# Expert tiles added straight into the result, with the shared network ahead of the expert loop

### What is the reference?

```python
scores = softmax(xt @ router_w + router_b) + router_bias      # 2048 x 16
# the best 2 of 4 expert groups, and of those the best K = 2 experts a token
gate = zeros(T, E).at[arange(T)[:, None], idx].add(vals)
for each expert e:                                            # INTER = 128
    h = silu(xt @ w1 + b1) * (xt @ w2 + b2)
    y = y + gate[:, e, None] * (h @ w3 + b3)
z = silu(xt @ sw1 + sb1) * (xt @ sw2 + sb2) @ sw3 + sb3       # hidden 256
return x + (y + z).reshape(shape)
```

### What does the change do?

The up and down products of groups 2 and 3 move ahead of the loop, and their up products also take three fp32r passes; ScalarE and GpSimd split the x of these groups too, into the buffers of groups 0 and 1. The sum of x, shared result and expert bias is stored to the output ahead of the loop. Each token's two gates are stored behind its row of `xt_rows`, so a gathered row is 514 wide; VectorE picks the gate of a slot and multiplies the hidden row by it. The scatter adds into the output (unused slots go to 128 spare rows behind it). A scatter waits for all before it when its tile begins a new expert, as do the first ones and the last. The read-back and the additions after the loop are gone. The scratch for GpSimd's descriptors is set to 8192.

```diff
@@ shared network (TensorE) @@
-                        if g < EARLY:
-                            for n_product, (a, b) in enumerate(PRODUCTS):
...
-                        else:
-                            last = mm(psum[:, bank + w, :], sw12[:, w, c, cols], xT[:, g, c, :],
-                                      start=(c == 0), stop=(c == C - 1))
...
+                        for n_product, (a, b) in enumerate(PRODUCTS):
+                            last = mm(psum[:, bank + w, :], w12_split[:, a, w, c, cols],
+                                      x_split[:, g % EARLY, b, c, :],
+                                      start=(c == 0 and n_product == 0),
+                                      stop=(c == C - 1 and n_product == len(PRODUCTS) - 1))
+                last.then_inc(up_done, 1)
...
             shared_up(1, 1)
-            gates_transposed()
-            shared_down(0)
-            shared_down(1, [0])
+            gates_transposed(range(2))
+            pe.wait_ge(split_ready, FIRST_SPLITS + GT)
+            shared_up(2, 0)
+            gates_transposed(range(2, NG))
+            shared_up(2, 1)
+            pe.wait_ge(split_ready, SPLITS)
+            shared_up(3, 0)
...
             last.then_inc(dispatch_done, 1)
-            shared_down(1, range(1, GT - 1))
+            shared_up(3, 1)
+            for g in range(NG):
+                shared_down(g, range(GT) if g < NG - 1 else range(GT - 1))
...
             last_expert = expert_of(tiles - 1)
-            pe.wait_ge(xgT_ready, tiles + 2)
-            shared_up(2, 0, between={(0, 1): lambda: hidden_transposed(1, tiles),
-                                     (0, 2): lambda: down(1, last_expert, tiles, tiles_less_2)})
-            shared_up(2, 1)
-            shared_up(3, 0)
-            shared_up(3, 1)
-            pe.wait_ge(y_ready, tiles)
-            shared_down(2)
-            shared_down(3)
+            hidden_transposed(1, tiles)
+            down(1, last_expert, tiles, tiles_less_2)
@@ scatter (GpSimd) @@
             def scatter_rows(rows_of, slot):
                 nc.gpsimd.indirect_dma_start(
-                    out=y_dram[:, :],
+                    out=out[:, :],
                     out_offset=bass.IndirectOffsetOnAxis(ap=rows_of.bitcast(U32), axis=0),
-                    in_=y_sb[:, slot, :], in_offset=None, bounds_check=ASSIGN - 1, oob_is_err=False,
+                    in_=y_sb[:, slot, :], in_offset=None, compute_op=ALU.add,
                 ).then_inc(scattered[slot], 16)
 
             def gather_ahead(i):
-                pool.wait_ge(xgT_done, i + 3)
+                pool.wait_ge(xgT_ready, i + 3)
                 gather(i + 6)
 
             def scatter(i):
+                if i == 0:
+                    for h in range(2):
+                        pool.wait_ge(out_stored[h], 16 * (NT // 2))
+                elif i <= RING:
+                    pool.wait_ge(scattered[(i - 1) % RING], 16 * ((i - 1) // RING + 1))
+                else:
+                    new = pool.value_load(new_expert[0:1, i:i + 1], min_val=0, max_val=16)
+                    for k in range(i - 1, max(i - RING, RING - 1), -1):
+                        hold(scattered[k % RING], new + 16 * (k // RING))
                 pool.wait_ge(y_ready, i + 1)
                 scatter_rows(to_row[:, i:i + 1], i % RING)
...
+            hold(scattered[2], count_of(pool, N_SCATTERED + 2))
+            hold(scattered[0], count_of(pool, N_SCATTERED))
+            hold(scattered[3], count_of(pool, N_SCATTERED + 3))
+            hold(scattered[1], count_of(pool, N_BEFORE_LAST))
             scatter_rows(to_slot[:, 1:2], 1)
...
@@ expert tile (VectorE) @@
+                tt(gate_pick[:, slot:slot + 1], xg[:, slot, DIM + 1:DIM + 2], pick[:, 1, bass.ds(i, 1)], ALU.mult
+                   ).then_inc(gate_picked, 1)
+                dve.wait_ge(gate_picked, done)
+                V.scalar_tensor_tensor(out=gate_slot[:, slot:slot + 1], in0=xg[:, slot, DIM:DIM + 1],
+                                       scalar=pick[:, 0, bass.ds(i, 1)], in1=gate_pick[:, slot:slot + 1],
+                                       op0=ALU.mult, op1=ALU.add)
...
-                tt(g_sb[:, b, :], s_sb[:, b, :], h_sb[:, b, 1, :], ALU.mult).then_inc(g_ready, 1)
...
+                V.scalar_tensor_tensor(out=g_sb[:, b, :], in0=s_sb[:, b, :], scalar=gate_slot[:, slot:slot + 1],
+                                       in1=h_sb[:, b, 1, :], op0=ALU.mult, op1=ALU.mult).then_inc(g_ready, 1)
@@ SyncE @@
+            for t in range(NT):
+                sp.wait_ge(z_ready, t + 1)
+                sp.dma_start(out[t * P:(t + 1) * P, :], acc_tile(t)).then_inc(out_stored[t // (NT // 2)], 16)
...
-            for g in range(NG):
-                for k in range(TOPK):
-                    src = y_dram[k * TOKENS + g * GN:k * TOKENS + (g + 1) * GN, :]
-                    sp.dma_start(rows_k[:, g, k], src.rearrange("(t p) d -> p t d", p=P)
-                                 ).then_inc(rows_loaded[g], 16)
-            for g in range(NG):
-                store_group(sp, g)
-            sp.wait_ge(out_stored, 16 * NT)
@@ build @@
-    nc = bacc.Bacc("TRN2", target_bir_lowering=False, num_devices=1)
+    nc = bacc.Bacc("TRN2", target_bir_lowering=False, num_devices=1, dynamic_dma_scratch_size=8192)
```

More of the change, by code:

```diff
@@ L44, in adaln_moe_ffn @@
     ASSIGN = TOKENS * TOPK
+    ROW = DIM + TOPK
     TILES = (ASSIGN + E * (P - 1)) // P
@@ L52, in adaln_moe_ffn @@
     x_rows = x.rearrange("b c d -> (b c) d")
-    out_rows = out.rearrange("b c d -> (b c) d")
-    xt_dram = nc.dram_tensor("xt_rows", [TOKENS, DIM], F32, kind="Internal").ap()
-    y_dram = nc.dram_tensor("expert_rows", [ASSIGN, DIM], F32, kind="Internal").ap()
+    xt_dram = nc.dram_tensor("xt_rows", [TOKENS, ROW], F32, kind="Internal").ap()
     ctx = ExitStack()
@@ L152, in adaln_moe_ffn @@
                             for q in range(2))
[L155 to L160, removed]
+        x_again = ([xT[:, NG - 1, u, :] for u in range(GT)] + [xT[:, NG - 2, IB + u, :] for u in range(2)]
                    + [spare[:, u * DIM:(u + 1) * DIM] for u in range(2)])
-        gs_third = wexp_flat[:, NG * TOPK * GT * DIM:NG * TOPK * GT * DIM + IB * GN].rearrange(
-            "p (i n) -> p i n", i=IB)
         ident = sb("ident", [P, P])
@@ L192, in adaln_moe_ffn @@
         to_row = sb("to_row", [P, TW], I32)
+        new_expert = sb("new_expert", [P, TW], I32)
+        pad_row = sb("pad_row", [P, 1])
+        pick = sb("pick", [P, 2, TW + 2])
+        gate_pick = sb("gate_pick", [P, RING])
+        gate_slot = sb("gate_slot", [P, RING])
         from_row = sb("from_row", [P, TW + 2 * RING], I32)
@@ L266, in adaln_moe_ffn @@
         x_again_loaded = sem("x_again_loaded")
[L267 to L277, removed]
+        tops_stored = sem("tops_stored")
+        out_stored = [sem(f"out_stored{h}") for h in range(2)]
+        gate_picked = sem("gate_picked")
+        rows_landed = sem("rows_landed")
+        GATE_BANKS = (4, 5, 4, 5)
+        UP_BANKS = (0, 2, 6, 0, 2, 6, 0, 2)
+        DOWN_BANKS = (4, 5, 6, 7) * NG
         J_ACT = 8
         J_DVE = 22
-        SPLITS = EARLY * GT + 4
+        FIRST_SPLITS = EARLY * GT + 4
+        SPLITS = NT + 4
         MIXES = [(0, 1), (1, 2)] + [(t, t + 2) for t in range(2, NT, 2)]
@@ L289, in gs_of, with x_part @@
         def gs_of(g):
-            return (gs_first, gs_second, gs_third, gs_last)[g]
+            return gs_all[g]
         def split_of(u):
+            def x_part(v):
+                g, cols = v // GT, slice((v % GT) * P, (v % GT + 1) * P)
+                return xT[:, g, :, cols], x_split[:, g % EARLY, 0, :, cols], x_split[:, g % EARLY, 1, :, cols]
             if u < EARLY * GT:
-                g, cols = u // GT, slice((u % GT) * P, (u % GT + 1) * P)
-                return xT[:, g, :, cols], x_split[:, g, 0, :, cols], x_split[:, g, 1, :, cols]
+                return x_part(u)
+            if u >= FIRST_SPLITS:
+                return x_part(u - 4)
             n = 2 * C * SHARED // 4
@@ L320, in count_of @@
                          N_TILES_LESS_2: (2 * SURE - 2, 2 * PAIRS - 2),
+                         N_BEFORE_LAST: (8 * SURE, 8 * PAIRS),
                          **{N_SCATTERED + r: (8 * SURE + extra[r], 8 * PAIRS + extra[r]) for r in range(RING)}}[n]
             return engine.value_load(tile_counts[0:1, n:n + 1], min_val=low, max_val=high)
[L324 to L328, removed]
         @block.sync
@@ L352, in _ @@
             sp.dma_start(ebias_flat, expert_bias.to_broadcast([P, E * 2 * INTER])).then_inc(half_loaded[0], 16)
[L354 to L361, removed]
+            sp.wait_ge(gates_ready, 1)
+            with nc.allow_non_contiguous_dma(reason="two gates a row"):
+                sp.dma_start(xt_dram.rearrange("(t p) d -> p t d", p=P)[:, :, DIM:DIM + TOPK], tops[:, :, :]
+                             ).then_inc(tops_stored, 16)
+            sp.wait_ge(split_ready, SPLITS)
+            sp.wait_ge(gateT_done, NG)
```

(155 more changed lines are left out.)

104 lines of the change are left out of this document (47 added, 57 removed).

### What does the profiler show before the change?

The page is one execution under the profiler, slowest core; times in us unless marked ns, Lnnn a source line. Parts: engine busy times, 40 slices in busy tenths (PEclk is TensorE's granted clock), DMA queues, the critical chain, the costliest instruction groups (busy, mean ns, idle before and its releaser), DMA issues.

```text
span 258.7 us, 3961 instructions
## 1 busy us (share of the span) xinstructions
PE 241.6 (93%) x1092; PEld 163.8 (63%) x1093; DVE 148.6 (57%) x314; ACT 78.7 (30%) x169; POOL 111.2 (43%) x135
## 2 busy tenths in 40 slices
PE   7947989899999988999999999999999999999975
PEld 7815667688886445667777777777777744444331
DVE  0599698838979978333333444443333311198993
ACT  2223345421227300233333333333433331111300
POOL 7772355411011156365666666666664331000450
PEclk9999799999999999999999999999999999999999
DMA  6998387699154947964545534455554222999944
GB/s 212 344 416 330 144 296 264 236 298 386 51 202 146 422 177 198 357 226 159 165 163 169 175 124 152 132 175 174 173 165 162 82 87 77 392 389 386 402 181 162
DMA packets 20698, 57.90 MB, mean 224 GB/s; under 512 B 2533, under 2 KB 2533, under 8 KB 20428
## 3 DMA queue, kind: packets, MB, share of 16 engines
q1 hardware_dynamic: 15084, 39.89, 42.2%
q0 software_dynamic: 5600, 17.83, 20.6%
HBM read 40.94 MB, written 17.30 MB: 225 GB/s over the span
## 4 chain that ended last, share of the span: by engine, by line
PE 81%; DVE 15%; issue 2%; ACT 0%; POOL 0%; POOLq 0%
PE psum L546 72%; PE psum L692 6%; DVE r L945 3%; DVE xT L1175 3%; DVE xT L940 2%; DVE xT L914 2%; PE psum L589 2%; DVE xT L955 2%; PE psum L705 2%; DVE x_early L914 1%; DVE mix_bias L942 1%; DVE code_f L1109 0%; DVE late_region L914 0%; ACT late_region L810 0%; DVE r L1131 0%
## 5 line engine op out<-in xcount | busy, mean ns | idle before, releaser
L546 PE MATMUL psum<-wexp,r 128*128 x272 | 68.4, 381 | 0.4 <-DVE r L1131 0.3
L546 PEld LDWEIGHTS psum<-wexp,r 128*128 128x128 f32 x272 | 48.5, 190 | 22.8 <-issue 16.8
L914 DVE TENSOR_TENSOR r<-psum,ebias 128x256 f32<-128x256 f32 x34 | 14.4, 424 | 65.0 <-PE psum L546 63.4
L487 POOL DMA_INDIRECT expert_rows<-late_region,to_row x33 | 33.3, 1010 | 33.6 <-ACT late_region L857 28.8
L481 POOL DMA_INDIRECT late_region<-xt_rows,from_row x36 | 35.3, 980 | 17.3 <-issue 11.2
L546 PE MATMUL psum<-wexp,xt_sb 128*128 x68 | 34.8, 594 | 0.0
L851 ACT ACTIVATE r<-r 128x128 f32<-128x128 f32 x34 | 10.5, 310 | 57.6 <-DVE r L914 50.2
L546 PE MATMUL psum<-xT,shared_sb 128*128 128x512 f32 x64 | 28.0, 594 | 0.0
L857 ACT ACTIVATE late_region<-psum 128x512 f32<-128x512 f32 x34 | 20.3, 598 | 13.9 <-issue 7.7
L1131 DVE COPY r<-psum 128x512 f32<-128x512 f32 x36 | 24.5, 680 | 0.0
L692 PE MATMUL psum<-ident,late_region 128*128 128x128 f32 x144 | 21.6, 273 | 1.0 <-DMA late_region<-xt_rows,from_row 1.0
(11 more groups left out here) (175 smaller groups left out, 310.1 us busy)
## 6 DMA issues: line engine op xcount, KB each, us to landing
wexp<-expert_pack SPq DMA_DIRECT2D x16, 768.0 KB, 5.4
wexp<-expert_rows SPq DMA_DIRECT2D x8, 1024.0 KB, 13.2
xt_rows<-xt_sb SPq DMA_DIRECT2D x16, 256.0 KB, 2.6
x_early<-x SPq DMA_DIRECT2D x2, 1024.0 KB, 7.9
late_region<-x SPq DMA_DIRECT2D x2, 1024.0 KB, 12.4
ebias<-expert_bias SPq DMA_DIRECT2D x1, 2048.0 KB, 7.6
out_dram<-x_early SPq DMA_DIRECT2D x8, 256.0 KB, 9.3
shared_sb<-shared_pack SPq DMA_DIRECT2D x1, 1536.0 KB, 16.3
```

What stands on the lines that cost most here:

```text
L487: nc.gpsimd.indirect_dma_start(out=y_dram[:, :], out_offset=bass.IndirectOffsetOnAxis(ap=rows_of.bitcast(U32), axis=0), in_=y_sb[:, slot, ...
L546: return nc.tensor.matmul(dst, lhsT, rhs, start=start, stop=stop)
L914: return nc.vector.tensor_tensor(dst, a, b, op)
```

### How fast was the old version?

| | before |
|---|---|
| median of 3 runs | 261.33 us |
| profiled execution: time, span | 260.61 us, 258.7 us |
| granted TensorE clock, mean | 0.993 |
| PE, DVE, ACT, POOL busy in the span | 93%, 57%, 30%, 43% |
| mean traffic | 224 GB/s, 57.90 MB |
| window 104.90 to 211.12 us (expert loop): PE, DVE, POOL busy | 105.54, 40.79, 61.79 us |
| the same window: DMA share, traffic | 0.49, 165 GB/s |
| window 230 to 245 us: DMA share, traffic | 1.05, 392 GB/s |

### Did it help?

The changed kernel takes 280.81 us (median of 10 runs, 279.38 to 287.1) against 261.4 us before. In the profiled execution TensorE was granted a clock of 0.88 in the first 56 us, and the expert loop starts 5.3 to 6.0 us later than in traces of the new design with 0.97 to 1.00 there. Nine of the kernel's twelve executions had spans of 277.5 to 280.2 us, this one 283.5, so positions are compared here by differences within a trace.

A forecast was written before the change was run, and what follows sets the result against it. TensorE was taken to bound the loop at 3.13 us a tile. Span 258.7 - 47.6 (old tail) + 36 (work ahead of loop) + 7 (new tail) = 254.1, plus 1.9 profiling excess: 256.0 us, range 252.0 to 274.0.

The forecast's parts named there:

- Moving the shared network costs 36 us ahead of the loop: Ahead of the loop: up products 22.3 us, eight down tiles 15.5 us, about 2 us of waits vanishing; loop starts 36 us later.
- Four result buffers hide some 12 us of landing: Expert loop: four result buffers cover some 12 us of the adding scatters' landing; TensorE's tile then was 3.13 us.
- The adding transfer fits into the tile period: Expert loop: adding scatters also read their destination; DMA engines, 49% busy before, would still fit at three quarters busy.
- Two tiny gate operations on VectorE are free: Expert loop: VectorE gains two tiny gate operations and stays under half busy; the sum gives them no time.
- The end behind the loop takes 7 us: New tail: one tile's hidden transpose, down product and copy, then GpSimd's last scatter and its landing; 7 us, an estimate.
- The way to slower that was named: Expert loop: adding transfers or their descriptors need 4 us a tile, not 3.13; 34 tiles cost 30 us more, 286 us.
- The smaller scratch for GpSimd's descriptors: Expert loop: descriptors in a smaller ring, an alternative cause of 4 us a tile and 286 us.

### Why was the prediction wrong?

The forecast was 256.0 us, faster, in a range of 252 to 274; the kernel takes 280.81 us, 19.4 us more than the 261.4 before. **The main cause is the adding scatter together with the order it needs.** With a plain scatter into distinct rows and no waits for order in the loop, and everything else as changed, the kernel took 267.25 us: 13.6 of the 24.8 us by which the forecast was missed, and of the 19.4 us by which the change is slower; even so it was 2.6% slower than the kernel before. With only the waits removed, rows made distinct, it took 272.8; with only the adding removed, 269.8.

- **Moving the shared network costs 36 us ahead of the loop: right.** The first bias addition of the loop came at 104.2 us before and at 139.1 to 139.8 in the four traces of the new design with an early clock of 0.97 to 1.00, 35 us later (in three with 0.88 to 0.94 at 141.7 to 145.1). The 96 additional up products took 22.6 us (44.9 less 22.3).
- **"Four result buffers hide some 12 us of landing", so the loop keeps 3.13 us a tile: wrong, and the step that decided.** The sum had no term for the waits that the change adds. A scatter into a sum has to wait until the scatter before it has landed when the expert changes. In the kernel after, 4.65 to 5.13 us pass from a scatter's start to the release of what waits for its landing. Another 1.0 to 1.1 us pass before the next scatter starts, so such scatters come 5.7 to 6.2 us apart, TensorE's tiles 3.25. Four in a row and one more behind them cost GpSimd 13.7 us (29.6 less five pairs of 3.18), more than the 12 us that the forecast had four buffers hide; the gathers in the same queue came late as well, and the buffers ran dry: without the waits and with distinct rows the loop was 113.3 us long, in the kernel after 120.8. The four waits at the loop's start look alike and cost nothing that can be measured: without them the kernel took 279.93 us. They put GpSimd's scatters 5.3 us further behind their tiles, which the buffers hid.
- **The adding transfer fits into the tile period: nearly right.** The estimate was three quarters of the DMA engines busy; 0.82 was measured without the waits. GpSimd's 1.58 us for a scatter instead of 1.01 leaves it with 3.18 us of work a tile. Both together cost the loop only 2.2 us once no wait hangs on them (113.3 to 111.1 us), and the whole kernel 5.5 (272.8 to 267.25).
- **Two tiny gate operations on VectorE are free, as it is under half busy: wrong in kind, small in size.** VectorE is indeed busy for 54.9 of 120.8 us, but the operations lie between the bias addition and the hidden row that TensorE waits for. With them the steady tile period is 3.25 us, without them 3.14, as before; where stalls at new experts follow, leaving them out gained nothing (281.87 us).
- **The end behind the loop takes 7 us: undersized by 7.** Counted as in the forecast, from 3.2 us behind the last bias addition, the kernel after needs 14.4 us (17.6 less 3.2). The timeline of its last stretch:

```profile
265.91 0.42 DVE L922 TENSOR_TENSOR r<-psum,ebias 128x256 f32<-128x256 f32 x1 [1.51 <-PE psum L561]
...
270.29 0.47 PE L714 MATMUL psum<-ident,r 128*128 128x128 f32 x1 [2.98 <-issue]
...
271.23 2.07 PE L561 MATMUL psum<-wexp,xt_sb 128*128 x2 [0.47 <-ACT xt_sb L862]
273.34 0.60 ACT L872 ACTIVATE x_early<-psum 128x512 f32<-128x512 f32 x1 [2.26 <-PE psum L561]
274.22 0.19 POOL L549 COPY to_slot<-to_row 128x1 int32 x1 [4.01 <-ACT x_early L872]
277.70 1.57 POOL L496 DMA_INDIRECT out_dram<-x_early,to_slot  x1 [3.30 <-issue]
```

  TensorE stands for 2.98 us in front of the last transposition. Its last product takes 2.07 us where the loop's take 1.02: after TensorE had gone idle, the granted clock fell from the higher level, 2.4 GHz, to the lower, 1.2 GHz (0.50 over this product, 0.61 in the mean of the last 17.9 us). GpSimd stands for 3.30 us in front of the last scatter, most of it for reading four counts and waiting by them, one after another (some 0.64 us each). The last scatter ends the span 5.8 us after its start.

- **The way to slower that was named, 4 us a tile in the transfers and 286 us, came near by another mechanism, which is luck.** The mean from the first to the last tile is 3.66 us (120.8 over 33), but it is 3.43 over the first 19 steps and up to 7.17 behind the change of experts.

In sum, from the forecast by the trace of the run without waits and adding: 7.4 us in the loop (111.1 against 103.7), 3.7 at the end (13.9 against 10.2 behind the last bias addition), 1.1 less ahead of it, and 1.3 by which the median lies above the profiled time; to this come the 13.6 us of adding and order. That is 24.9 of 24.8. Of the 7.4 us about 4 are the gate operations (0.12 us on each of 33 steps) and 2.3 one step of 5.50 us at the 29th tile, whose wait the trace does not name; the rest is not settled. The smaller scratch for GpSimd's descriptors, which the forecast named as a risk, stayed in every run of the new design; GpSimd's own time shows no sign of it (0.97 us for a gather and 0.99 for a plain scatter, 0.98 and 1.01 before), and a run without it was not made.

The Trainium skill, page "DMA: Bandwidth & Descriptors", section "Rules for kernel authors", says that an accumulating DMA reads its destination and writes it later, and that one has to wait for the earlier DMA's semaphore. No run here shows what happens without the wait: with an adding scatter, waits were taken away only where rows could not meet. The section "Anatomy of one DMA — SWDGE (gpsimd) path" has 2.0 us plus bytes over 436e3 for a DMA that GpSimd issues; for 256 KB that is an estimate of 2.6 us. By it the waits would be shorter than a tile. The trace does not agree for the adding scatter of 128 rows, with its 4.65 to 5.13 us from GpSimd's start to the release, and the measurement decides. For the plain scatter, 2.7 to 3.0 us, estimated from the spacing of scatters that wait for one another, lie near it.

### What carries over to other kernels?

Before turning a write into an adding one, count the places where the sum imposes an order, and price each with a full landing, not with the issue time. Then compare the sum of waits in a row with what the buffers hide: here four at the loop's start were hidden, and five close together further on were not. Look at what stands behind such a wait in the same queue: here the gathers of later tiles. Work that moves off the end leaves a new end of serial steps, so write it down step by step: 7 us became 14 here. A small operation on an engine that is half busy is not free if it lies in the chain that the busiest engine waits for.

### What did the runs show of the hardware?

An indirect scatter of 128 rows of 2 KB cost GpSimd 1.58 us when adding and 0.99 when writing. From its start to the release of what waited for its landing, 4.65 to 5.13 us passed when adding, and by the spacing of the scatters an estimated 2.7 to 3.0 when writing. The DMA engines' share in the loop was 0.82 against 0.46 at nearly the same traffic (147 and 149 GB/s). The queue of these transfers held 7776 packets when adding and 5600 when writing, so 64 more for each of 34 scatters.
